# Batch 0's projection, tokens and the feed-forward weights under batch 1's attention

**Profiler page.** One profiled execution on the slowest core, in us unless ns is written; L12 is line 12 of the kernel. 1 busy time (PEld: TensorE's weight loads), 2 busy tenths in 40 slices (PEclk: granted clock), 3 DMA queues, 4 the chain that ended last, 5 costly groups with the idle time before them and its releaser, 6 DMA issues.

```text
span 588.0 us, 7747 instructions
## 1 busy us (share of the span) xinstructions
PE 520.7 (89%) x2938; PEld 294.9 (50%) x2939; DVE 467.7 (80%) x614; ACT 338.1 (57%) x424; POOL 60.2 (10%) x65
## 2 busy tenths in 40 slices
PE   5798898997989999999999999999999997963563
PEld 3344676775864444544454445444544434741332
DVE  4696397875375888898889889998898899578994
ACT  1776766644035666566656666666566673164772
POOL 4000034244310000000000000000000000014111
PEclk9899899999898999999999999999999998995865
DMA  5316210002301000000000000040000001000000
GB/s 148 142 22 122 52 35 19 20 1 72 109 0 36 1 19 18 19 1 18 20 18 2 19 18 19 11 150 20 18 1 0 1 1 43 3 1 0 19 28 27
DMA packets 25652, 18.71 MB, mean 32 GB/s; under 512 B 3984, under 2 KB 24384, under 8 KB 25616
## 3 DMA queue, kind: packets, MB, share of 16 engines
q1 hardware_dynamic: 25616, 18.23, 11.0%
HBM read 16.58 MB, written 1.25 MB: 30 GB/s over the span
## 4 chain that ended last, share of the span: by engine, by line
PE 63%; DVE 16%; issue 10%; ACT 8%; POOL 1%; DMA 1%; POOLq 0%; ACTq 0%; DVEq 0%
PE ps L1321 15%; PE ps L1271 12%; PE ps L1309 9%; PE ps L1164 7%; PE ps L1359 4%; DVE e_buf L865 3%; PE ps L1253 3%; PE ps L1330 3%; PE ps L1120 2%; DVE r L892 2%; DVE r L890 2%; ACT r L579 2%; ACT r L577 1%; DVE att L898 1%; PE ps L1208 1%
## 5 line engine op out<-in xcount | busy, mean ns | idle before, releaser
L566 ACT ACTIVATE e_buf<-ps,m_bias 128x1024 f32<-128x1024 f32 x128 | 135.2, 1107 | 11.4 <-PE ps L1309 11.3
L1321 PE MATMUL ps<-e_buf,v_all 128*64 128x512 f32 x512 | 124.9, 609 | 3.2 <-DVE e_buf L865 1.7
L865 DVE TENSOR_SCALAR e_buf<-e_buf 128x2048 f32<-128x2048 f32 x64 | 78.0, 1218 | 6.9 <-ACT e_buf L566 6.8
L876 DVE TENSOR_TENSOR e_sum<-e_sum,e_buf 128x2048 f32<-128x2048 f32 x32 | 73.0, 2283 | 0.0
L1321 PEld LDWEIGHTS ps<-e_buf,v_all 128*64 128x64 f32 x512 | 32.5, 137 | 68.7 <-issue 56.0
L542 ACT ACTIVATE k_hi<-ps 128x512 fp32r<-128x512 f32 x32 | 19.2, 600 | 73.2 <-PE ps L1271 73.2
L1309 PE MATMUL ps<-q_hi,k_hi 64*128 64x512 f32 x256 | 57.9, 448 | 2.5 <-DVE xt_lo L816 1.9
L1309 PE MATMUL ps<-q_hi,k_lo 64*128 64x512 f32 x256 | 50.9, 394 | 0.0
L1309 PE MATMUL ps<-q_lo,k_hi 64*128 64x512 f32 x256 | 50.8, 393 | 0.0
L1309 PEld LDWEIGHTS ps<-q_hi,k_hi 64*128 64x128 f32 x256 | 24.2, 185 | 36.0 <-issue 32.1
L1120 PE MATMUL ps<-x_t,w_t 128*128 128x512 f32 x72 | 34.5, 624 | 4.5 <-ACT w_t L448 4.5
(11 more groups left out here) (216 smaller groups left out, 964.5 us busy)
## 6 DMA issues: line engine op xcount, KB each, us to landing
ctx_raw<-in_ctx_dram SPq DMA_DIRECT2D x8, 256.0 KB, 3.2
w_raw<-in_L_xattn_Wq_dram SPq DMA_DIRECT2D x16, 128.0 KB, 2.2
w_raw<-in_L_xattn_Wkv_dram SPq DMA_DIRECT2D x16, 128.0 KB, 2.3
x_in<-in_x_dram SPq DMA_DIRECT2D x1, 1024.0 KB, 5.5
w_rows<-in_L_attn_W_in_dram SPq DMA_DIRECT2D x2, 512.0 KB, 4.3
wv_raw<-in_L_xattn_Wkv_dram SPq DMA_DIRECT2D x1, 1024.0 KB, 10.3
cd_late<-ac_dram SPq DMA_DIRECT2D x4, 256.0 KB, 8.3
x<-in_x_dram SPq DMA_DIRECT2D x1, 1024.0 KB, 5.3
```

What stands on the lines that cost most here:

```text
L566: act.activation(e_buf[:, u % SLOTS, t], ps[:, 2 * t:2 * t + 2], ACT.Exp, bias=m_bias[:, col:col + 1], scale=AD ** -0.5).then_inc(e_done, 1)
L865: dve.tensor_scalar(e, e, E_LO, E_HI, ALU.max, ALU.min).then_inc(clip_done, 1)
L876: dve.tensor_tensor(e_sum[:], e_sum[:], e_buf[:, u % SLOTS], ALU.add).then_inc(sum_done, 1)
L1321: mm = pe.matmul(ps[AD * h:AD * (h + 1), 4 + g % 2], v_all[:, JT * b + jt, p * P + AD * h:p * P + AD * (h + 1)], e_buf[:, u % SLOTS, t, h] ...
```

**Timings so far.**

| | before |
|---|---|
| time, median of 3 runs (lowest, highest) | 588.56 us (588.28, 591.35) |
| the profiled execution: its own time | 589.75 us |
| the profiled execution: span | 588.0 us |
| PE busy | 520.7 us (89%) |
| DVE busy | 467.7 us (80%) |
| ACT busy | 338.1 us (57%) |
| POOL busy | 60.2 us (10%) |

**Computes.**

```python
sim = jnp.clip(jnp.where(mask[:, None, None, :], q @ k^T * SCALE, max_neg), -5.0, 5.0)
out = (softmax(sim) @ v).transpose(0, 2, 1, 3).reshape(B, N, INNER) @ Wo + bo
...
def act_quant(x):
    scale = 127.0 / jnp.clip(jnp.max(jnp.abs(x), axis=-1, keepdims=True), 1e-05)
    return jnp.clip(jnp.round(x * scale), -128.0, 127.0) / scale
def weight_quant(w):
    scale = 1.0 / jnp.clip(jnp.mean(jnp.abs(w)), 1e-05)
    return jnp.clip(jnp.round(w * scale), -1.0, 1.0) / scale
def bitlinear(x, w, b):
    return jnp.einsum('bsd,fd->bsf', act_quant(rmsnorm(x)), weight_quant(w)) + b
...
x = layernorm(x + mixer(x))
x = layernorm(x + xattn(x, ctx_1024, mask))
x = layernorm(x + bitlinear(gelu(bitlinear(x, w1, b1)), w2, b2))
```

**Change tried.** Batch 0's projection is computed by TensorE in groups 9 and 10 of attention, its tokens are transposed in groups 11 and 12, and its LayerNorm, sizes and rounding are spread over DVE, ACT and POOL in groups 11 to 15. The feed-forward weights are loaded into the room of batch 0's values (behind that projection), scaled and rounded in groups 11 to 15, two of the three passes over them by ACT, and half transposed in group 15. They and the tokens share PSUM bank 7 with the projections for the next group; the sums of the weights use bank 5. The rest of the weights, and all of batch 1's projection and tokens, stand between the first tiles of the feed-forward. The tiles are unrolled in place of loops. The arithmetic stays the same; the buffers are laid out anew. The diff, cut to its core:

```diff
+        o_t = SbufMap(nc, wo_at, m.at).put("o_t", [P, DK, T], F32)
+        biases = SbufMap(nc, rest, m.at).put("biases", [P, 2 * DK, T], F32)
+        b1_sb, b2_sb = biases[:, 0:2, 0:S], biases[:, 2, 0:D]
+        m = SbufMap(nc, v_at, v_at + 8 * V_TILE)
+        wf_raw = m.put("wf_raw", [P, 2, FF * DK], F32)
+        wf_abs = m.put("wf_abs", [P, 4, FF], F32)
+        m = SbufMap(nc, v_at, v_at + 2 * V_TILE)
         w1_t = m.put("w1_t", [P, DK, FF], BF16)
         w2_t = m.put("w2_t", [P, FF // P, D], BF16)
-        b1_sb = m.put("b1_sb", [P, FF], F32)
-        b2_sb = m.put("b2_sb", [P, D], F32)
-        id_b = m.put("id_b", [P, P], BF16)
+        m = SbufMap(nc, v_at + 2 * V_TILE, v_at + 4 * V_TILE)
+        xq_t = m.put("xq_t", [P, TT, DK, P], BF16)
+        m = SbufMap(nc, v_at + 4 * V_TILE, v_at + 8 * V_TILE)
+        wf_q = m.put("wf_q", [P, 2, FF * DK], BF16)
+        xq = m.put("xq", [P, TT, D], BF16)
+        xq_f = m.put("xq_f", [P, 2, D], F32)
+        sq_x = m.put("sq_x", [P, 2, D], F32)
...
-                    sp.wait_ge(wo_lo, DK)
                     sp.wait_ge(qk_pe, 3 * PAIRS + 3)
-                    sp.dma_start(wf_1[:].rearrange("p (a d) -> p a d", d=D), w1.rearrange("(a p) d -> p a d", p=P)).then_inc(ld_wf, 16)
-                    for a in range(DK):
-                        sp.dma_start(wf_2[:, DK * a:DK * (a + 1), 0:S], w2[P * a:P * (a + 1)].rearrange("p (h f) -> p h f", f=S)).then_inc(ld_wf, 16)
-
-
-            sp.wait_ge(norm_done, GROUPS)
-            sp.dma_start(b1_sb[:], b1.unsqueeze(0).broadcast_to([P, FF])).then_inc(ld_fb, 16)
-            sp.dma_start(b2_sb[:], b2.unsqueeze(0).broadcast_to([P, D])).then_inc(ld_fb, 16)
-            with sp.Fori(0, TT // 2) as it:
-                for j in range(2):
-                    sp.wait_ge(y3_done, 2 * it + j + 1)
-                    dst = out.rearrange("b (i p) d -> (b i) p d", p=P)[ds(2 * it + j, 1)].rearrange("o p d -> p (o d)")
-                    sp.dma_start(dst, y_out[:, j]).then_inc(y_st[j], 16)
+                    sp.dma_start(b1_sb, b1.rearrange("(a f) -> a f", f=S).unsqueeze(0).broadcast_to([P, 2, S])).then_inc(ld_fb, 16)
+                    sp.dma_start(b2_sb, b2.unsqueeze(0).broadcast_to([P, D])).then_inc(ld_fb, 16)
+                if g == PAIRS + 5:
+                    sp.wait_ge(ot_pe, DK)
+                    sp.dma_start(wf_raw[:, 0].rearrange("p (a d) -> p a d", d=D), w1.rearrange("(a p) d -> p a d", p=P)).then_inc(ld_wf, 16)
+                    sp.dma_start(wf_raw[:, 1].rearrange("p (a f) -> p a f", f=FF), w2.rearrange("(a p) f -> p a f", p=P)).then_inc(ld_wf, 16)
+
...
+            token_root(0)
+            size_root(0)
+            output_base(0)
+            hidden_root(0)
+            hidden_root(1)
+            token_root(1)
+            tile_root(0)
+            hidden_root(2)
+            size_root(1)
+            tile_root(1)
+            hidden_root(3)
+            output_base(1)
+            for i in range(2, TT):
+                tile_root(i)
+                if i + 2 < TT:
+                    hidden_root(i + 2)
...
+            def weights_scaled(n):
+                act.wait_ge(wq_step, 2)
+                act.wait_ge(idb_done, 3)
+                act.activation(wf_raw[:, n], wf_raw[:, n], ACT.Identity, bias=round_at, scale=wscale[:, n:n + 1]).then_inc(wq_scaled, 1)
+
+            def weights_whole(n):
+                act.wait_ge(wq_clipped, n + 1)
+                act.activation(wf_q[:, n], wf_raw[:, n], ACT.Identity, bias=unround_at).then_inc(wq_done, 1)
+
...
-                if u >= LAST - 2:
-                    for k in range(2):
-                        weight_sizes(k, u - LAST + 2)
+                if (g, step) in ((9, 3), (10, 3)):
+                    attended(0, g - 9, 7)
+                if (g, step) == (11, 3):
+                    weight_sizes(0, 0)
+                    weight_sizes(0, 1)
+                if (g, step) == (12, 0):
+                    weight_sizes(1, 0)
+                    weight_sizes(1, 1)
+                if g == 13 and step >= 2:
+                    weights_scaled(step - 2)
+                if (g, step) == (14, 3):
+                    squares(0)
+                if g == 15 and step < 2:
+                    weights_whole(step)
+                if (g, step) == (15, 2):
+                    ff_weights(0)
+            ff_weights(1)
+            whole_tokens(0)
             inverse(GROUPS - 1)
+            ff_weights(2)
             result_upper(GROUPS - 1)
 
-
...
-            squares(0)
-            for n in range(2):
-                ff_weights(n)
-            attended(1, 1)
-            for n in range(2, 4):
-                ff_weights(n)
-            whole_tokens(0)
-            hidden(0, 0)
-            squares(1)
-            act.wait_ge(f_sq, TT)
-            hidden_squares(0, 0)
-            whole_tokens(1)
-            hidden(1, 1)
-            with act.Fori(0, TT // 2 - 1) as it:
-                for j in range(2):
-                    tile(2 * it + j, j)
-            for j in range(2):
-                tile(TT - 2 + j, j, 1 - j)
+
+            hidden(0)
+            ff_weights(3)
+            hidden_squares(0)
+            hidden(1)
+            attended(1, 0, 0)
+            for i in range(TT):
+                rounded(i)
+                if i + 1 < TT:
+                    hidden_squares(i + 1)
+                if i == 2:
+                    whole_tokens(1)
+                transposed(i)
+                if i + 2 < TT:
+                    hidden(i + 2)
+                if i == 0:
+                    attended(1, 1, 1)
+                if i == 1:
+                    squares(1)
...
+            def token_sums(b, tiles, banks):
+                for i in tiles:
+                    dve.wait_ge(y2_pe, i // 2 + 1)
+                    dve.tensor_tensor(x1[:, i], ps[:, banks[i // 2 % 2], (i % 2) * D:(i % 2 + 1) * D], x1[:, i], ALU.add).then_inc(ln2_step, 1)
+
+            def token_moments(b, tiles):
+                for i in tiles:
+                    dve.wait_ge(ln2_step, i + 1)
+                    dve.bn_stats(bn6[:, i], x1[:, i]).then_inc(ln2_stat, 1)
+
+            def token_variances(b):
+                tiles, cols = range(BT * b, BT * (b + 1)), slice(BT * b, BT * (b + 1))
+                for i in tiles:
+                    dve.wait_ge(ln2_stat, i + 1)
+                    dve.bn_aggr(mv[:, i], bn6[:, i]).then_inc(ln2_mean, 1)
+                dve.wait_ge(ln2_mean, BT * (b + 1))
+                dve.tensor_scalar(ln_v[:, cols], mv[:, cols, 1], EPS, None, ALU.add).then_inc(ln2_var, 1)
+
+            def token_norms(b, tiles):
+                dve.wait_ge(ln2_r, b + 1)
+                for i in tiles:
+                    dve.tensor_scalar(x1[:, i], x1[:, i], mv[:, i, 0:1], ln_rstd[:, i:i + 1], ALU.subtract, ALU.mult).then_inc(x2_done, 1)
+
+            def token_sizes(tiles):
+                for i in tiles:
+                    dve.wait_ge(x2_done, i + 1)
+                    dve.tensor_reduce(f_am[:, i:i + 1], x1[:, i], AX.X, ALU.max, apply_absolute_value=True).then_inc(f_max, 1)
+
+            def token_squares(b):
+                cols = slice(BT * b, BT * (b + 1))
+                dve.wait_ge(f_sq, BT * (b + 1))
+                dve.tensor_scalar(f_ms[:, cols], f_ss[:, cols], 1.0 / D, EPS, ALU.mult, ALU.add).then_inc(f_var, 1)
+
...
+                if (g, step) in ((11, 3), (12, 3)):
+                    token_sums(0, range(2 * (g - 11), 2 * (g - 11) + 2), (7, 7))
+                if (g, step) in ((12, 1), (13, 1)):
+                    token_moments(0, range(2 * (g - 12), 2 * (g - 11)))
+                if (g, step) == (13, 2):
+                    token_variances(0)
+                if (g, step) == (13, 3):
+                    token_norms(0, range(0, 2))
+                if (g, step) == (14, 1):
+                    token_norms(0, range(2, 4))
+                if (g, step) == (14, 3):
+                    token_sizes(range(0, 2))
+                    weights_clipped(0)
+                if (g, step) == (15, 0):
+                    weights_clipped(1)
+                    token_sizes(range(2, 4))
+                if (g, step) == (15, 1):
+                    token_squares(0)
+                    token_scales(0)
+                if g == 15 and step >= 2:
+                    token_whole(0, range(2 * (step - 2), 2 * (step - 1)))
             add(LAST)
             fold(GROUPS - 1)
...
+            hidden(0)
+            norm(GROUPS - 1)
+            result_lower(GROUPS - 1)
+            hidden(1)
+            sizes(0)
+            mean_square(0)
+            for i in range(TT):
+                scale(i)
+                if i + 1 < TT:
+                    sizes(i + 1)
+                if i == 2:
+                    token_squares(1)
+                whole(i)
+                if i == 1:
+                    token_sums(1, range(BT, TT), (1, 6))
+                    token_moments(1, range(BT, TT))
+                    token_variances(1)
```

(201 more changed lines are left out.)

229 lines of the change are left out of this document (91 added, 138 removed).

**Outcome.** New time over old: 1.0149, so slower.

| | before | after |
|---|---|---|
| time, median (lowest, highest) | 588.59 us (588.28, 591.35) | 598.18 us (597.12, 598.47) |
| ratio after / before, 95% interval | | 1.0149 (1.0116 to 1.0182) |
| span of the profiled execution | 588.0 us | 595.4 us |

The change makes the kernel slower by 1.5%, 9.6 us between the medians.

What follows compares the result with a forecast made beforehand. TensorE was taken to bound attention and DVE the feed-forward tiles. Last e_tot near 511.5 (15 + 6 us later) plus an 80 us tail gave 591.5, put at 592.5 us for a lower clock; range 577 to 603.

Steps and rivals of the forecast that it cites:

- the growth of attention: In attention: batch 0's moved work adds 15 us on TensorE and 6 us more for DVE's pieces.
- the gain behind attention: After the last e_tot: the tail falls to about 80 us against 97 before.
- TensorE is full in attention, so batch 0's projection, tokens and transposes cost about 15 us there.: Attention: TensorE busy 99.37 of 100 us; the projection takes 11 us, with tokens, weight transposes and bank waits 15 us.
- DVE's pieces bunched in the last two groups cost 6 us more.: Last two groups of attention: DVE's softmax sums are already the chain, so its new pieces add 6 us.
- The last e_tot comes 21 us later, near 511.: End of attention: the last e_tot, which began at 490.44 us, should come near 511.
- The tail takes about 80 us against 97.: From the last e_tot to the end: about 80 us against 97 before, some 17 us of DVE work removed.
- the 25 us from e_tot until DVE has batch 1's tokens: Start of the tail: norm wait about 7 us, projection twice 5.47 us with tile 0 between; tokens added about 25 us after e_tot.
- 1 us in all for a lower clock: Batch 1's projection: TensorE's granted clock may fall, raising the forecast from 591.5 to 592.5 us.
- Then 55 us remain (43 of DVE's work, 12 of waits).: Tail after batch 1's tokens: about 43 us of DVE work, 6 of waits between its tiles, 6 in the last tile.
- about as forecast (17): After attention: DVE loses three weight passes of 2.4 us and half of seven 2.8 us token groups, some 17 us.
- The tiles keep their pace of 5.7 us.: Feed-forward tiles: DVE sets their pace, unrolled or not, so it stays at 5.7 us.
- The other side: Attention gaps hide the work, it grows only 12 us, tile 1's wait is short: 577 us; faster by over 0.5% given 0.36.

**Why the prediction was wrong.**

The forecast was 592.5 us, slightly slower. The direction and the growth of attention held; the gain behind attention did not come in full, and the kernel became 9.6 us slower, not 3.9.

The main cause of the slowdown is that batch 0's work was moved under engines that were already full, and that the way from the end of attention to batch 1's tokens did not become shorter for it. Attention grew by 20.2 us and what follows shrank by only 10.9. With 46 of the 48 matmuls of batch 0's projection left out, the changed kernel took 587.5 us, as long as the kernel before (ratio 0.9986, 0.9968 to 1.0005): the price of that projection under attention, 10.5 us, is the size of the loss.

In the kernel before the same projection took 12.7 us of the chain behind attention. Moving it should have paid for itself, and did not. From the start of the last e_tot (DVE's sum that ends a group of attention) to DVE's sums of batch 1's tokens the kernel before took 30.4 us, with that projection in it, and the changed kernel 32.3 us, without it. About 5 us of it had filled the wait for batch 1's last norm, which was done only 5.1 us after the projection began; and in the changed kernel that norm comes 4.4 us later, counted from e_tot. The account of the norm is read from the two timelines; only its largest term, GpSimd's addition, was tested.

- *TensorE is full in attention, so batch 0's projection, tokens and transposes cost about 15 us there.* Right in kind, a little high. Groups 9 to 12, with the projection and the tokens, grew by 12.3 us (the weight transposes fall into group 15), and leaving 46 of the 48 matmuls out gave 10.5 us back, 5.25 and 5.24 us a half, the whole price of the 23 that were missing in each. While it ran, ACT and DVE stood idle for 5.4 and 4.3 us.
- *DVE's pieces bunched in the last two groups cost 6 us more.* Right in kind, a little low: groups 13, 14 and 15 grew by 8.0 us. With the clips and the rounding there cut to 16 columns 3.9 us of it went; the rest was not isolated.
- *The last e_tot comes 21 us later, near 511.* 20.2 us of growth measured, at 508.7, since the stretch ahead of group 9 was 1.9 us shorter in this execution.
- *The tail takes about 80 us against 97.* **This is the step that failed**: it took 86.7 us from the last e_tot's start, and in it one term was mis-sized, the 25 us from e_tot until DVE has batch 1's tokens. They were 32.3 us. Of the 7.3 us more, 5.0 lie in front of batch 1's projection: it was to wait about 7 us for the last norm and began 12.0 us after e_tot's start. GpSimd's addition of b2 to batch 0's tokens, 4.2 us, had been moved beside the last e_tot, which then took 3.25 us in place of 1.23; the four matmuls of the sums behind it took 1.98 us in place of 1.08, at a granted clock of 0.50; and DVE's first step of tile 0 (hid, 1.28 us) stands ahead of the norm in its queue. Another 1.4 us are the first half of the projection, 6.87 us at a granted clock of 0.82 for the 5.47 us that were counted; the forecast had allowed 1 us in all for a lower clock. The last 0.9 us lie in tile 0 and the steps behind the second half. Moving the one addition behind the roots of tiles 0 and 1 brought the kernel to 594.0 us (one run of four took 598.4) and the term to 28.7 us. The 3.7 us that are left were located in the timeline as said and not tested one by one. With batch 1's projection left out (46 of 48 matmuls, 11.9 us) the kernel took 591.8 us, 6.3 us less, so about half of that work set the time and tile 0's own way the rest.
- *Then 55 us remain (43 of DVE's work, 12 of waits).* Right: 54.4 us. Busy us by engine, from the last e_tot's end to the token sums, and from there to the end:

```profile
511.98:541.05 29.07, 22.67 (x105) 14.86 (x108) 12.79 (x23) 15.45 (x19) 1.12 (x2) 0.87 0.00 1
541.05:595.40 54.35, 23.95 (x137) 14.29 (x136) 40.79 (x123) 27.43 (x39) 11.82 (x17) 0.62 0.06 20
```

In the first stretch DVE is busy 12.8 of 29 us, in the second 40.8 of 54. In the kernel before it was busy 72.2 us of the 96.3 from the last e_tot's end to the end:

```profile
491.67:588.00 96.33, 59.53 (x323) 39.88 (x324) 72.15 (x190) 48.78 (x70) 17.15 (x22) 0.77 0.05 18
```

So 18.6 us of DVE's work left the tail, about as forecast (17), and the tail became only 10.9 us shorter: 12.8 us behind the sums of batch 1's tokens (67.2 to 54.4), while the stretch in front of them grew by 1.9 us.

- *The tiles keep their pace of 5.7 us.* Nearly: 5.46 us ((579.62 - 568.70) / 2 between reductions of neighbouring tiles), 0.2 us better a tile.
- *The other side: attention grows by only 12 us and the wait in tile 1 is short, 577 us.* It did not come. The waits in front of the tokens went the other way.

That batch 1 stands inside the tiles is not the reason: with its work put back ahead of tile 0 the kernel took 597.3 us (ratio 1.0165 against 1.0149). Its tokens then came 25.7 us after e_tot's start, and the tail was as long as before that edit, 86.9 for 86.7 us, as tile 0 came later. So to have the tokens early is not enough: DVE stood idle for some 30 us of the tail in both, against 24 in the kernel before.

**What to carry to other kernels.**

Before work is moved under a stage, read which engine that stage is full on: a tail's work on that engine is only moved, not hidden. Then ask what the work did where it stood: here part of it filled a wait in the tail, and that part brings nothing back when it goes. A burst of foreign matmuls in an in-order queue also idles the engines that live on its results, so the slack seen on them is not there at that moment. When an engine's order is redone, look for each small helper on GpSimd beside which DVE instruction it comes to lie.

**What the hardware showed that was not expected.**

- GpSimd and DVE took turns on additions of two tiles in on-chip memory: DVE's 128x1024 addition took 3.25 us beside GpSimd's and 1.23 us in the 15 other groups, GpSimd's took 4.22 us there and 2.37 us when it was moved behind the roots of tiles 0 and 1, while the DVE addition that was already running (2.28 us) lost nothing. In every run that kept this order e_tot took 3.24 or 3.25 us.
- The granted clock of TensorE behind attention, in the two halves of batch 1's projection of the changed kernel:

```profile
520.72:527.60 6.88, 6.88 (x25) 5.34 (x26) 4.41 (x8) 4.40 (x6) 0.56 (x1) 0.82 0.00 0
533.07:538.60 5.53, 5.48 (x24) 4.16 (x23) 1.15 (x1) 0.01 (x1) 0.00 (x0) 1.00 0.00 0
```

The first half ran partly at the lower of the two levels, 1.2 GHz, after an idle time of 4.78 us in front of the sums and short bursts behind them, and took 6.87 us; the second, behind tile 0, was at 2.4 GHz throughout and took 5.5. The Trainium skill (TensorE: Matmul & The Clock Gate, What's actually happening) says that TensorE's clock is throttled by default and released by activity; the trace agrees. With GpSimd's addition moved away the idle time was 2.76 us; the sums still ran at the lower level (1.98 us, a granted clock of 0.50), but the first half took 5.75 us at 1.00. In the four traces with the long e_tot and the whole projection the first half took 6.9 to 7.1 us, in the two with the short one 5.75. So the 2.0 us that GpSimd took from e_tot came to 3.6 us at the token sums: 2.0 in e_tot, 0.5 up to the projection and 1.1 in its first half. That the longer idle time is what lowered the clock is not shown by itself.
